# Last context's softmax sums by DMA round trip, sorted tokens loaded in halves, expert registers loaded earlier

### What is the reference?

```python
# x: 16 x 56 x 128, context: 16 x 1500 x 128, 16 heads of 64, 8 experts of width 512
xn = ln(layernorm(x)); cn = ln(context)
q, k, v = heads(xn @ Wq), heads(cn @ Wk), heads(cn @ Wv)
k, v = [null_k, k], [null_v, v]                  # one null key in front
attn = softmax(q k^T * scale)                    # over 1501 keys
x = x + tanh(g0) * ln((attn v) @ Wo)
t = layernorm(x)
e = argmax(t @ wr + br)                          # top-1 expert of each token
x = x + tanh(g1) * (gelu(t @ w1[e] + b1[e]) @ w2[e] + b2[e])
```

### What was edited?

The last context now takes the same path as the others: S7 gather, `total`, reciprocal, r write, Rb broadcast, `normalise`. `null_row`, `totals`, `shares`, `divide`, `an_hi` and `an_lo` are gone. The projection of the last context moves from after unit 3 to after unit 6, and the transpose of the last tokens from after unit 7 to after unit 11. The transposed load of sorted tokens is cut into two halves; units 7 and later wait for the second. The 14 expert registers are loaded after step 9 of the last context instead of after its end. In the context before the last, two token transposes move from step 10 to step 11, the routing product from step 11 to step 0 of the last context, and VectorE's routing from step 0 to step 1.

```diff
-        U_Y, U_TOK = 3, 7
+        U_Y, U_TOK = 6, 11
 ...
             sp.wait_ge(xs_out, 16 * ND)
-            sp.dma_start_transpose(xsT, xs_dram[:, :]).then_inc(xs_in, 16)
+            for h in range(2):
+                rows_ = slice(h * NS // 2, (h + 1) * NS // 2)
+                sp.dma_start_transpose(xsT[:, :, rows_], xs_dram[rows_, :]).then_inc(xs_in[h], 16)
+            sp.wait_ge(a_copied, b)
+            sp.wait_ge(a2_copied, b)
+            sp.wait_ge(tot_done, b - 1)
+            sp.dma_start(S7[:, :], Af[0:1, :].rearrange("o (r t) -> o r t", t=RT)).then_inc(s7_in, 16)
+            sp.wait_ge(r_done, b)
+            sp.dma_start(r_dram[0, :].rearrange("(r t) -> r t", t=RT), R7[:, :]).then_inc(r_out, 16)
+            sp.wait_ge(r_out, 16 * b)
+            sp.wait_ge(an_done, b - 1)
+            sp.dma_start(Rb[:, :], r_dram[0:1, :].partition_broadcast(128)).then_inc(rb_in, 16)
 ...  # GpSimd
-                if f["dispatch"]:
-                    null_row()
-                if f["prep"] and f["main"] and f["znext"]:
+                if f["prep"] and f["main"]:
                     null_exponent(b + 1, 1 - p)
                 if f["tokens"]:
                     tokens()
-                    root(0)
                     root(1)
 ...
                 ch.link(pool.tensor_scalar(xhl[:, ts, 0, :], v, 1.0, 0.0, ALU.mult, ALU.add))
+                root(0)
 ...
+            total(b - 1, 1)
+            wait_ge(rb_in, 16 * b)
+            normalise(1)
             root(2)
 ...  # ScalarE
-                    if c == 2 and f["main"] and f["prep"]:
+                    if c == 2 and f["main"]:
                         null_weight(b, p)
-                    if f["tokens"] and c == 10:
+                    if f["tokens"] and c == 11:
                         xt_copy(2, X[:, 1], 0, GT, 1.0, 0.0)
                         xt_copy(3, X[:, 0], GT, ND, 1.0, 0.0)
-                    if f["dispatch"] and c == 3:
-                        act.wait_ge(nrow_done, 1)
-                        act.activation(nullrow[:, :], nullrow[:, :], ACT.Exp, bias=shift0[0:1, 0:1]).then_inc(prow_done, 1)
 ...  # VectorE
-                    if f["dispatch"] and c == 0:
+                    if f["dispatch"] and c == 1:
                         route(0, ND, oneh[:, 0:ND, :])
 ...
-                if u == 0:
-                    dve.wait_ge(a_copied, B)
-                    dve.wait_ge(tot_ready, 1)
-                    dve.reciprocal(R7[:, :], X[:, 1, 400:400 + RT]).then_inc(r_done, 1)
                 if u == 1:
-                    divide(0)
-                    divide(1)
-                if u == 2:
-                    an_lo(0)
-                    an_lo(1)
+                    reciprocals(B - 1)
 ...  # TensorE
-                    if f["tokens"] and c == 10:
+                    if f["tokens"] and c == 11:
                         pe.wait_ge(y_done, B - 2)
                         transpose_tokens(1, 0, GT, X[:, 1])
                         transpose_tokens(2, GT, ND, X[:, 0])
-                    if f["tokens"] and c == 11:
+                    if f["dispatch"] and c == 0:
                         route(4, 0, ND)
+                    if f["dispatch"] and c == 9:
+                        choose()
 ...
+            def choose():
+
+                pe.wait_ge(ej_done, 1)
+                regs = [pe.alloc_register(f"expert{j}") for j in range(NU)]
+                pe.load(regs, ej_i[0:1, :])
+                at.extend(pe.snap(r, min_val=0, max_val=E - 1) * (2 * F) for r in regs)
 ...
-            pe.wait_ge(ej_done, 1)
-            regs = [pe.alloc_register(f"expert{j}") for j in range(NU)]
-            pe.load(regs, ej_i[0:1, :])
-            at = [pe.snap(r, min_val=0, max_val=E - 1) * (2 * F) for r in regs]
-            pe.wait_ge(xs_in, 16)
+            pe.wait_ge(xs_in[0], 16)
             pe.wait_ge(wsplit, 2 * E)
             up(0, at[0])
-            totals()
             up(1, at[1])
-            shares()
             for u in range(NU):
+                if u + 2 == NU // 2:
+                    pe.wait_ge(xs_in[1], 16)
```

More of the change, by code:

```diff
@@ L173, in gated_cross_attention_moe_kernel @@
         b1st = sb("b1st", [1, F])
-        onef = sb("onef", [1, 128])
         wh = sb("wh", [128, E, 2, F], fp16)
@@ L280, in gated_cross_attention_moe_kernel @@
         root_done = sem("root_done")
[L281 to L286, removed]
         oneh_done = sem("oneh_done")
@@ L293, in gated_cross_attention_moe_kernel @@
         xs_out = sem("xs_out")
-        xs_in = sem("xs_in")
+        xs_in = [sem("xs_in_first"), sem("xs_in_second")]
         ys_out = sem("ys_out")
@@ L359, in iterate @@
                 body(b, b % 2, flags(b))
-        X_flat = X[:, :, :].rearrange("p a n -> p (a n)")
         Y_BANKS = (A[0:TT, 0, :], A[0:TT, 1, :], X[0:TT, 0, :], A[0:TT, 0, :])
@@ L571, in _ @@
             ch.link(pool.memset(mhalf[:, :], -0.5))
-            pool.memset(onef[:, :], 1.0)
             ch.link(pool.memset(shift0[:, :], SHIFT))
@@ L663, in root @@
                 pool.tensor_tensor(rr[:, k:k + 1], mv[:, k, 1:2], mhalf[0:TT, 0:1], ALU.pow).then_inc(root_done, 1)
-            def null_row():
-                pool.wait_ge(slot_done, B)
-                pool.tensor_tensor(nullrow[:, :], nullrow[:, :], qh[0:1, 1, :], ALU.add).then_inc(nrow_done, 1)
             def wide8(v, n):
@@ L751, in _ @@
                 body(b, b % 2, flags(b))
+            b = B
+            total(b - 1, 1)
+            wait_ge(rb_in, 16 * b)
+            normalise(1)
             root(2)
@@ L937, in hidden @@
                 act.activation(gh[:, u % 4, 0:FC * TT], s, ACT.Copy).then_inc(gh_done, 1)
[L939 to L943, removed]
             for u in range(NU):
                 hidden(u)
-                if u == 2:
-                    an_hi(0)
-                    an_hi(1)
                 if u == U_TOK + 2:
@@ L1337, in _ @@
                     empty(1)
-                if u == U_TOK + 3:
+                if u == U_TOK + 2:
                     dve.wait_ge(x7_done, 1)
@@ L1582, in ranks @@
                 ins.then_inc(rank_ready, 1)
[L1584 to L1603, removed]
+            def choose():
[3 more added lines that the diff above has]
+                at.extend(pe.snap(r, min_val=0, max_val=E - 1) * (2 * F) for r in regs)
+            at = []
             wh_v, wl_v = (v[:, :, :, :].rearrange("p e a f -> p (e a f)") for v in (wh, wl))
@@ L1634, in down @@
                         pe.wait_ge(a2_copied, B)
-                    if u == 8:
-                        pe.wait_ge(div_done, 2)
                     if u == 12:
```

### What did one profiled run look like?

The page is one execution under the profiler, slowest core; times in us unless marked ns, Lnnn a source line. Parts: engine busy times, 40 slices in busy tenths (PEclk is TensorE's granted clock), DMA queues, the critical chain, the costliest instruction groups (busy, mean ns, idle before and its releaser), DMA issues.

```text
span 687.2 us, 14199 instructions
## 1 busy us (share of the span) xinstructions
PE 649.0 (94%) x4656; PEld 382.2 (56%) x4656; DVE 543.4 (79%) x962; ACT 445.6 (65%) x539; POOL 418.3 (61%) x489
## 2 busy tenths in 40 slices
PE   3788999998999999999999999999999999898995
PEld 2645555555555655555545654565456444555995
DVE  5976979895979798988888898979897969473445
ACT  2406777776586867676767667676767676575454
POOL 7479554888358754776478636863586975443003
PEclk9959999999999999999999999999999999998899
DMA  9336071343527251816090718161815120012012
GB/s 243 56 105 71 12 72 48 97 70 34 59 58 106 57 60 43 121 44 73 28 137 27 91 27 129 35 91 27 120 45 137 29 46 28 0 41 58 2 42 59
DMA packets 81978, 45.18 MB, mean 66 GB/s; under 512 B 65058, under 2 KB 75362, under 8 KB 81946
## 3 DMA queue, kind: packets, MB, share of 16 engines
q1 hardware_dynamic: 80936, 43.85, 37.3%
q0 software_dynamic: 448, 0.80, 0.4%
q10 hardware_dynamic: 562, 0.10, 0.1%
HBM read 28.73 MB, written 2.52 MB: 45 GB/s over the span
## 4 chain that ended last, share of the span: by engine, by line
PE 69%; DVE 7%; POOL 7%; issue 6%; DMA 5%; ACT 3%; POOLq 0%; SPq 0%; DVEq 0%; ACTq 0%
PE S L1448 25%; PE A L1468 24%; PE X L1507 10%; DVE PP L1105 2%; DMA zTh<-z_hi 2%; DMA raw<-ctx_dram 1%; DVE mx L1171 1%; PE X L1517 1%; DVE st L965 1%; PE A L1392 1%; DMA early<-xs_scratch 1%; POOL xs_scratch L703 1%; POOL z_lo L533 1%; PE X L1533 1%; PE X L1534 1%
## 5 line engine op out<-in xcount | busy, mean ns | idle before, releaser
L812 ACT ACTIVATE S<-S,mb 125x896 f32<-125x896 f32 x192 | 187.6, 977 | 161.2 <-PE S L1448 159.0
L1105 DVE TENSOR_TENSOR PP<-S,PP 125x896 f16<-125x896 f32 x192 | 208.3, 1085 | 55.8 <-ACT PP L817 55.8
L1171 DVE TENSOR_REDUCE mx<-X 128x1 f32<-128x500 f32 x336 | 215.6, 671 | 26.6 <-PE X L1507 20.6
L1468 PE MATMUL A<-PP,z_hi 125*128 125x448 f16 x768 | 208.8, 353 | 0.1
L817 ACT ACTIVATE PP<-S 125x896 f16<-125x896 f32 x192 | 175.7, 915 | 5.6
L1507 PE MATMUL X<-zTh,qh 128*128 128x500 f16 x336 | 130.3, 393 | 12.3 <-DVE mx L1171 7.9
L1468 PE MATMUL A<-PP,z_lo 125*128 125x448 f16 x384 | 124.0, 354 | 0.0
L1468 PEld LDWEIGHTS A<-PP,z_hi 125*128 125x128 f16 x768 | 75.2, 98 | 70.8 <-issue 0.9
L1448 PE MATMUL S<-qh,zTh 128*128 128x448 f16 x384 | 104.9, 355 | 2.5 <-DVE PP L1105 2.5
L1448 PE MATMUL S<-qh,zTl 128*128 128x448 f16 x384 | 104.4, 354 | 0.0
L1448 PE MATMUL S<-ql,zTh 128*128 128x448 f16 x384 | 104.4, 353 | 0.0
(11 more groups left out here) (259 smaller groups left out, 939.4 us busy)
## 6 DMA issues: line engine op xcount, KB each, us to landing
raw<-ctx_dram SPq DMA_DIRECT2D x14, 750.0 KB
Rb<-r_scratch SPq DMA_DIRECT2D x15, 448.0 KB, 3.6
wst<-in_w_dram SPq DMA_DIRECT2D x16, 256.0 KB
w<-in_w_dram SPq DMA_DIRECT2D x8, 256.0 KB
raw<-ctx_dram SPq DMA_DIRECT2D x2, 672.0 KB
early<-in_Wkv_dram SPq DMA_DIRECT2D x2, 512.0 KB, 9.8
xs_scratch<-Wo_s SPq DMA_DIRECT2D x1, 784.0 KB, 5.8
ys_scratch<-raw SPq DMA_DIRECT2D x3, 224.0 KB, 2.5
```

The lines of the kernel that those rows point to most:

```text
L812: act.activation(s, s, ACT.Exp, bias=mb[:, p, c:c + 1]).then_inc(e_done, 1)
L1105: dve.tensor_tensor(Pl[:, k, :].rearrange("p (a r) -> p a r", a=2), S[0:CK, 2 * (c % 2):2 * (c % 2) + 2, 0:HR], Ph[:, k, :].rearrange("p ( ...
L1171: dve.reduce_max(mx4[:, np_].rearrange("q k t -> q (k t)")[:, j:j + 1], X[:, j % 2, 0:KB], AX).then_inc(mx_red, 1)
L1468: ins = mm(A[:, a, 0:HR], z[:, p, c, :], q[:, k, a * HR:(a + 1) * HR], start=(c == 0 and n < 2), stop=(c == NC - 1 and n >= 4))
```

### How fast was the old version?

| what | before |
|---|---|
| median of 3 runs | 689.22 us |
| profiled execution, its span | 688.98 us, 687.2 us |
| PE, DVE, ACT, POOL busy | 94%, 79%, 65%, 61% |
| S7 gather, r write, Rb broadcast: issue to landing | 3.4, 1.4, 3.9 us |
| GpSimd L537, L539, L540 (one `normalise`) | 2.10, 0.94, 1.88 us |
| Gelu table load L933, Gelu L933, fp16 copy L937 | 1.28, 0.53, 0.54 us |
| VectorE L1272, a unit's low half | 0.62 us |
| transposed load of the sorted tokens, to landing | 6.9 us |

### What did the forecast say?

The prediction took TensorE's program order to set the tail. From 689.2 us it took off 7.3 us in the tail and 3.3 us in the middle, giving 678.6 us, range 674.5 to 683.5.

### What happened to the run time?

Run time went down by 1.4%.

The changed kernel takes 678.43 us (median of 4 runs, 677.5 to 679.43) against 688.09 us for the kernel before measured beside it (median of 4, 686.9 to 690.19): ratio 0.9857, 95% interval 0.9824 to 0.989, so 7.6 to 12.1 us less. The profiled execution took 677.50 us, its span is 675.4 us.

The account below looks back on a forecast made before the run.

Parts of the forecast that it names:

- main term of the prediction: Tail, between unit 0's up-products and first down-products: taking the sums and the spreading of reciprocals off TensorE gives about 9.0 us.
- The token transposes: Middle: input ready one step later removes 2.11 us of waiting and 1.5 us of half-clock cost; 3.3 of 3.6 us gained.
- The expert registers: Ahead of unit 0 at 630.36: the 1.65 us wait is register loads; moving them counts 0.5 us of gain.
- moved to step 9 they stall the last products by about as much: Last context's products: register loads placed there cost nearly the 1.65 us they free ahead of unit 0, leaving 0.5 us.
- 1 us for that wait: Unit 0, before its down-products: waiting for table load, Gelu and halves, partly hidden before by the sums, takes 1 us off.
- the first units will now run in that half-clock stretch: minus 1.2 us: First expert units after the last product: they run at the half clock the sums had, taking 1.2 us off the gain.
- the final gather only shifts: End of the kernel: the last gather of results moves in time only; no gain or loss was counted.
- The round trip's length: Last context's sums over DMAs and GpSimd: some 16 us after the copy, ending near unit 6's end, so its projection waits little.
- The strongest way to a slower kernel: Round trip behind the transposed loads takes twice 16 us, projection and later units wait, second half-clock stretch: about 693 us; slower 0.03.

### Why the time fell, and where the prediction was right and wrong

**Main cause.** The last context's sums and the spreading of their reciprocals stood in TensorE's program order between the first up-products and the first down-products of the expert units: 6.06 us and about 2.9 us, in a stretch at half clock (granted clock 0.50, 1.2 GHz). Moved to DMAs, GpSimd and VectorE, they no longer hold TensorE: their 15.15 us run beside the units. With this part alone the kernel took 680.13 us against 686.43, and the tail from the last product to the last copied results was 7.80 us shorter (two executions with the same tail differed by 1.36 us). With the load and the registers early but both blocks kept, the kernel took 682.74 us, and its tail is still 4.97 us longer than that of the changed kernel. This was the main term of the prediction, and it held. That the work was moved behind something, and not only made shorter, is seen in the last context's projection: it starts right behind unit 6, 2.0 us after the round trip has ended.

**The token transposes.** Forecast: 3.3 us, from a wait of 2.11 us for VectorE and 3 us at half clock behind it. With the transposes and the routing one step later and, beside one `root` on GpSimd that moves with them, nothing else changed, the kernel took 684.48 us against 686.43, and the profiled stretch was 3.95 us shorter. The wait was on the path. The half clock behind it did not come every time, and what decides it is not shown: the same 2.11 us of wait left the clock at 1.00 in the profiled executions of two kernels that keep the transposes where they were (one with the load and the registers early alone, one with the round trip alone), and there the stretch was 37.28 us, not 38.95. So the move is worth 2.28 us in an execution whose clock holds and 3.95 us in one whose clock falls. The Trainium skill, page "TensorE: Matmul & The Clock Gate", section "What's actually happening", says that a gate sets TensorE's clock by how busy it has been of late, and that the point at which the level changes differs from run to run of one kernel. These traces fit that only loosely: they are of three kernels that are alike up to this wait, one execution of each, with one fall in three.

**The expert registers.** The 1.65 us of wait ahead of unit 0 was read as the register load. That was right: with the registers loaded at the end again and the sorted tokens landing in halves, the wait was 1.65 us again. The step "moved to step 9 they stall the last products by about as much" failed: the stretch up to the last product is 35.00 us with them in step 9 and 35.00 us without. TensorE shows no gap behind step 9; that it still had queued products to work off is the likely reason, but was not shown. The whole wait went away, but the tail was only 0.93 us shorter (0.5 us was forecast) in the one pair of executions that differs by this alone, as unit 0 then waits 0.92 us ahead of its down-products for its Gelu, which stands behind the table load on ScalarE. The prediction had put 1 us for that wait.

**Half clock in the first units.** The step "the first units will now run in that half-clock stretch: minus 1.2 us" failed: the changed kernel's clock was 1.00 from the last product through all the units of sorted tokens. Something else took most of what that step had set aside: the first two units took 2.03 and 1.96 us where they had taken 1.32 and 1.78 us behind the blocks, 0.89 us more, both at clock 1.00. So the down-products stand 9.64 us sooner and the last copied results only 8.59. Why these units were quicker behind the blocks was not tried. The half-clock stretch was not fixed to that place. Where the wait of 1.65 to 1.74 us stood, the clock fell behind it in all four profiled executions, for about 7 and 10 us with the sums on TensorE and for about 3.4 us without them. With the wait gone and the sums kept, it fell too, in the middle of the one-column products of the sums. With neither it stayed at 1.00. The sums took 6.06 us at half clock and 3.60 us where most of them ran at full clock; how much of the whole gain is the clock alone is not separated further.

**The end.** The step "the final gather only shifts" failed: the last store of sorted results landed 3.3 us after its issue in place of 1.9, and the gather, which waits for it, began 3.57 us after the last copy in place of 2.20. A kernel with the round trip alone shows it as well (3.16 us), two that keep the sums on TensorE do not (2.21 us), so it comes with the round trip and the later places of the projection and the transposes. The store is issued about 1.1 us behind the one before it in place of 1.35 us; whether that makes it slower was not tried. Part of the loss comes back at the end: from the first gather to the end of the span it is 14.95 us in place of 15.76, mostly because the last output store lands in 2.7 us in place of 3.4.

**The round trip's length.** Forecast some 16 us from the copy of the sums; measured 15.15 us from the last product, some 14.5 us from the copy, and the projection waited for nothing. The strongest way to a slower kernel, a round trip of twice that length, did not occur. The gather of the sums landed in 2.3 us and the reciprocals' write in 1.6, each 3.5 KB. The Trainium skill, page "DMA: Bandwidth & Descriptors", section "Anatomy of one DMA — SWDGE (gpsimd) path", gives about 2.0 us as the fixed part of a transfer issued from GpSimd, whatever its size; these two, issued from SyncE, are one above and one below it.

**The sum.** Forecast 7.3 us in the tail and 3.3 in the middle, from 689.22 down to 678.6 us; measured 678.43. In the profiled pair the middle gave 3.95 us, the tail 8.59 us up to the last copied results; the late store took back 1.37 us and the end gave 0.81 us, so the tail gave 8.0 us. The close total is partly luck: the first units lost 0.89 us for another reason than the half clock that was forecast, and the late store took back part of what the other misses had given. It also hangs on the starting time. Against the kernel before measured beside it (688.09) the gain was 9.7 us; against the median of the 22 executions of the kernel before that ran beside the experiments (686.43) it is 8.0 us, of a forecast 10.6. The two parts made alone, the transposes and the round trip, gained 2.0 and 6.3 us by their medians, which comes near that. The profiled execution before took 688.98 us, 2.6 us more than that median, and had a fall of the clock in the middle, worth 1.67 us; the clock of unprofiled executions was not seen.

### What carries over to other kernels?

A small reduction written as one-column products holds its place in TensorE's program order, however few numbers it makes (here 6.06 us at half clock, 3.60 us mostly at full). If the consumer can be put some units later, a slow round trip over DMAs and GpSimd makes TensorE wait for nothing, as the 15.15 us here did not; the test is whether it ends before the unit behind which the consumer stands. Place a short wait by looking at what that engine still has queued: the register load made TensorE wait 1.65 us behind the last product, and no wait showed when it stood behind step 9. A wait on TensorE can cost more than its length, as the clock may fall behind it, but it does not always, so compare stretches over several profiles before giving the clock a fixed price.

### What did the runs show of the hardware?

- After the same 2.11 us of wait on TensorE the granted clock went to 0.50 for about 3 us in one profiled execution and stayed at 1.00 in two.
- The clock also fell to 0.50 with TensorE busy: in the kernel with the load early it was 1.00 up to 627.5 us and 0.50 from 628.6 us, and it fell during one-column fp32 products, which showed 2.48 us of work in the 2.50 us up to 627.5. The longest wait in front of them was 0.22 us.
- The first two expert units followed each other in 1.32 us behind the two blocks and in 2.03 us right behind the last product, both at a granted clock of 1.00.
- Two one-column products of the sums took 0.22 us at full clock and 0.43 us at half clock, start to start.
- The DMA store of the last 112 KB of sorted results took 1.9 us from issue to landing in the kernel before and 3.3 us in the changed one.
